# Last projections of layer 0: one key product for the last two token units, scores of heads 0 and 1 beside their maxima, first row of maxima earlier

## The chip, the cores and the metric

The kernel runs as one program on all 8 cores of one Trainium2 chip. Each pair of cores has one of the 4 batch elements, and each core of a pair has half of its 512 latent rows. The cores don't wait for one another. The metric is the device time of one launch, in microseconds (us), taken on the slowest core; smaller is better.

## The reference, cut to what matters

Two layers of cross attention. Layer 0 attends from 512 latents to 1601 context rows and the 512 latents themselves (2113 keys), with 16 heads of 32 channels and a mask over the context rows; an output projection, an RMS norm and a GELU MLP follow. Layer 1 attends from its result to the 1601 context rows with 32 query heads of 16 channels, and ends in a layer norm. The change touches the projections and first scores of layer 0 alone:

```python
h = jnp.concatenate([x, latents], axis=1)                 # 4 x 2113 x 512
q = (latents @ q_w + q_b).reshape(b, k_len, NH, DH)       # 16 heads of 32
kv = (h @ kv_w + kv_b).reshape(b, p + k_len, NH, DH, 2)
kmat, v = (kv[..., 0], kv[..., 1])
attn = jnp.einsum('bkhd,bnhd->bhkn', q, kmat) / DH        # 512 x 2113 a head
attn = jnp.where(full_mask[:, None, None, :], attn, -jnp.inf)
attn = jax.nn.softmax(attn.astype(jnp.float32), axis=-1)
```

## The kernel before, in words

Each core has L = 256 latent rows (QT = 2 tiles of 128) and all N0 = 2113 keys of its batch element (T0 = 17 tiles of 128, the last with 65). A list of items written out by `plan_layer0` sets the order; every engine walks the same list and takes its own items, in the list's order, so an engine never passes an item of its own that waits. An item is a letter with indices:

- U u: the tokens of unit u (TOK = 256 keys, 9 units, the last with 65) are rounded on ScalarE (L748) and the remainder is taken on GpSimd (L673), into one of two slots of `tok`.
- V t: values of key tile t, 12 matmuls with 512 columns on TensorE (L931) into `psB`, bias added on VectorE (L805).
- K g u, Ka g u, Kd g u: keys of head group g (4 heads each, groups 1 to 3) for unit u: 12 matmuls (L894) into a bank of `psR`, the high part by ScalarE (L733), the low part by VectorE (L821). The two parts go to a slot of `tile_c` and from there to device memory by a DMA that ScalarE issues (L701, `keys_out`). Group 0 is made from raw chunks earlier and stays on the chip.
- A h qt c, T h qt c: scores of head h, query tile qt, key chunk c (5 chunks of about 424 keys): one matmul (L943) into a bank of `psR`, and its row maximum by VectorE (L835).
- N h, M h, Ma h: the maxima of head h are joined on VectorE (L843 to L849), transposed by TensorE (L953) and written as two rows of the head's query stack by ScalarE (L753). The exponentials of a head need them.
- B h p, P h p: transposed scores of four key tiles (L968) and their exponential (L772). W h p: product with the values (L982). C, F, G: sums of the probabilities on GpSimd (L682, L688). Q g: queries of group g (L910).

`psR` has NR = 3 banks, handed out in the order of the list among K, A, M and Q (and Y, X, J). Each of them waits until the bank's user three places back in that ring has been read: a K by its Kd, an A by its T, an M by its Ma.

The list has three parts: units 0 to 8 with their values and keys; from unit A_FROM = 5 on, the 20 scores and maxima of heads 0 and 1 spread between them; then ("M", 0), ("Ma", 0); then what `plan_heads0` plans for heads 0 to 15 (a greedy planner with lengths and due times written by hand). The list of scores was cut in shares of an even number of entries, and ("N", 0) stands as one entry in its middle, so that from there on every share ends with an A whose T comes one share later, behind the next K, Ka, Kd.

The SyncE queue copies the query and key rows of heads 0 to 3 into `kst` and `qst` (L617), loads `tile_b` (L650), waits until all keys are stored (L652), and goes on with heads 4 to 15.

In the last units the list of before reads (Ka, Kd for short, behind their K): A1.0.1 U8 V14 T1.0.1 A1.0.2 V15 T1.0.2 A1.0.3 K1.7 Ka Kd T1.0.3 A1.0.4 K2.7 Ka Kd T1.0.4 A1.1.0 K3.7 Ka Kd T1.1.0 A1.1.1 V16 T1.1.1 A1.1.2 K1.8 Ka Kd T1.1.2 A1.1.3 K2.8 Ka Kd T1.1.3 A1.1.4 K3.8 Ka Kd T1.1.4 N1 M0 Ma0 A2.0.0 A2.0.1 M1 T2.0.0 B0.0.

Of the kernel before, what the change touches and what calls it, by code (L numbers as in the profile page):

```python
# [33 lines left out]
F32 = mybir.dt.float32  # L34
F32R = mybir.dt.float32r
I32 = mybir.dt.int32
ACT = mybir.ActivationFunctionType
AX = mybir.AxisListType

P = 128  # L40
B = 4
D = 512
KO = D // P
# [3 lines left out]
L = LAT // SHARE  # L47
QT = L // P
# [14 lines left out]
N0 = S + LAT  # L63
T0 = -(-N0 // P)
TPS = 1024 // L
STEPS0 = -(-T0 // TPS)
FULL0 = T0 // TPS
TOK = 2 * P
KOUT = 4

CH0 = [0, 424, 848, 1272, 1696, N0 + 1]
PR0 = [0, 400, 800, 1200, S, N0]
# [55 lines left out]
def rows(tile, n):  # L128

    return min(P, n - tile * P)  # L130
# [49 lines left out]
def plan_heads0():  # L180
# [25 lines left out]
    def ready(k, x):  # L206

        n = x[0]
        if k in TAKES_BANK and len(ring) >= NR and not done(*ring[len(ring) - NR]):
            return False  # L210
        if k == "A":
            return stack_in(n)
        if k == "T":
            return done("A", *x) and (n < 4 or done("N", n - 2))
        if k == "N":
            return done("T", n, QT - 1, 4) and (n < 3 or done("M", n - 2))
        if k == "M":
            return n < 2 or done("N", n)
        if k == "B":
            i = STEPS0 * n + x[1]  # L220
            return (not n or done("Ma", n)) and (i < 2 or done("P", *steps[i - 2]))
        if k == "P":
            if not done("B", *x):
                return False
            if x[1] == FULL0:
                return n < NLAST0 or (done("X", (n - NLAST0) // 4) and done("Y", (n - NLAST0) // 4))
            f = FULL0 * n + x[1] - NPT0
            return f < 0 or (done("W", *divmod(f, FULL0)) and done("C", *divmod(f // 2, 2)))
        if k == "C":
# [24 lines left out]

    while any(todo.values()):
        busy = True
        while busy:
            busy = False
            for engine, kinds in ENGINES0.items():
# [11 lines left out]
                k = chosen[1]  # L271
# [16 lines left out]
def plan_layer0():  # L288

    keys = [(k, 0, c) for c in FIRST_CHUNKS[1:] for k in ("K", "Ka", "Kd")] + [(k, 0) for k in ("Q", "Qa", "Qd")]  # L290
    first = [("K", 0, 0), ("Ka", 0, 0), ("Kd", 0, 0), ("U", 0), ("I",)]
    a = [(k, h, qt, c) for h in (0, 1) for qt in range(QT) for c in range(5) for k in "AT"]
    a.insert(2 * 5 * QT, ("N", 0))
    a.append(("N", 1))
    units = -(-N0 // TOK)
    for u in range(units):
        if u == 0:
            first += [("S", g) for g in range(1, H0 // 4)]
        first += [("U", u + 1)] * (u + 1 < units)
        share = 3 * KEYS_AT.get(u, 0)  # L300
        first += keys[:share]
        keys = keys[share:]
        work = [[("V", x)] for x in range(2 * u, min(2 * u + 2, T0))]
        work += [[(k, g, u) for k in ("K", "Ka", "Kd")] for g in range(1, H0 // 4)]
        for i, x in enumerate(work):
            first += x
            if u >= A_FROM:
                left = len(work) - i + 5 * (units - 2 - u) + 4 if u + 1 < units else len(work) - i
                share = 2 * -(-len(a) // 2 // left)
                first += a[:share]  # L310
                a = a[share:]
    assert not a and not keys
    first += [("M", 0), ("Ma", 0)]
    return first + plan_heads0()


# [169 lines left out]
def layer0_attention(nc, ctx, ios, keep, sem):  # L486
# [25 lines left out]
    pen = V[:, 6:11, :].rearrange("p a n -> p (a n)")[:, 0:N0 + 1]  # L512
    with ExitStack() as before_scores:
        wvs = before_scores.enter_context(nc.sbuf_tensor("l0_wvs", [P, 2, KO, D], F32R))
        tok = before_scores.enter_context(nc.sbuf_tensor("l0_tok", [P, 2, 2, KO, TOK], F32R))
        wks = before_scores.enter_context(nc.sbuf_tensor("l0_wks", [P, 2, KO - 1, D], F32R))
    pt = sb("pt", [P, NPT0, 1024])
    plast = sb("last_probabilities", [P, NLAST0, L])
# [54 lines left out]
    def unit(u):  # L573

        return min(TOK, N0 - u * TOK)

    def projected_to(item, part):

        if item in to_dram:
            return wv[:, to_dram[item] % KOUT, part * TOK:part * TOK + unit(item[2])].bitcast(F32R)  # L580
        if item[0] == "Q":
            return qhl[:, part, :]
        return {"K": khl, "J": k1}[item[0]][:, part, PR0[item[-1]]:PR0[item[-1] + 1]]

    def width(item):

        return unit(item[2]) if item in to_dram else L if item[0] == "Q" else PR0[item[-1] + 1] - PR0[item[-1]]

    def score_banks(n):

# [73 lines left out]
    def _(pool):  # L664
# [3 lines left out]
        for item in plan:  # L668

            if item[0] == "U":  # L670
                u, n = item[1], unit(item[1])
                pool.wait_ge(s_thi, u + 1)
                pool.tensor_tensor(tok[:, u % 2, 1, :, 0:n], hT[:, :, u * TOK:u * TOK + n], tok[:, u % 2, 0, :, 0:n].bitcast(F32),  # L673
                                   ALU.subtract).then_inc(s_tlo, 1)

            elif item[0] == "C":
# [14 lines left out]
    def _(act):  # L691
# [4 lines left out]
        def keys_out(item):  # L696

            _, g, u = item
            slot = to_dram[item] % KOUT
            act.wait_ge(s_split, kq[item])  # L700
            act.dma_start(later_keys[g - 1, :, :, u * TOK:u * TOK + unit(u)],  # L701
                          wv[:, slot, :].rearrange("p (a n) -> p a n", a=2)[:, :, 0:unit(u)]).then_inc(s_kout[slot], 16)

        sent = 0
        for item in plan:

            if item in to_dram and to_dram[item] > 1 or item == ("M", 0):
                keys_out(stored[sent])
                sent += 1

# [5 lines left out]
            if item in kq_act:  # L716
# [12 lines left out]
                if item in to_dram and to_dram[item] <= KOUT:  # L729
                    act.wait_ge(s_wlo, KO)  # L730
                elif item in to_dram:
                    act.wait_ge(s_kout[to_dram[item] % KOUT], 16 * ((to_dram[item] - 1) // KOUT))
                act.activation(projected_to(item, 0), psM[:, 0:width(item)], ACT.Identity, bias=bias_of(item)).then_inc(s_val, 1)  # L733

            elif item[0] == "S":
# [3 lines left out]
            elif item[0] == "U":  # L739
# [5 lines left out]
                        act.wait_ge(s_early[half], 16)  # L745
                if u >= 2:
                    act.wait_ge(s_m, m_uses[("K", KO - 1, u - 2)])
                act.activation(tok[:, u % 2, 0, :, 0:n], hT[:, :, u * TOK:u * TOK + n], ACT.Copy).then_inc(s_thi, 1)  # L748

            elif item[0] == "Ma":  # L750
                h, at = item[1], ("M", item[1])
# [125 lines left out]
    def _(pe):  # L877
        for item in plan:
# [7 lines left out]
            if item in to_dram:  # L886

                _, g, u = item
                n = unit(u) + unit(u) % 2
                pe.wait_ge(s_wk_lo, g)  # L890
                pe.wait_ge(s_tlo, u + 1)
                for ko in range(KO):
                    for a, c in SPLIT:
                        mm = pe.matmul(psM[:, 0:n], wks[:, a, g - 1, ko * P:(ko + 1) * P], tok[:, u % 2, c, ko, 0:n],  # L894
                                       start=(ko == 0 and a == c), stop=(ko == KO - 1 and (a, c) == SPLIT[-1]))
                mm.then_inc(s_m, 1)
            elif k in ("Q", "K"):
# [22 lines left out]

            elif k == "V":
                t = item[1]
                r = rows(t, N0)
                pe.wait_ge(s_tlo, t // 2 + 1)
                if t >= 4:
                    pe.wait_ge(s_vout, t - 3)
                for ko in range(KO):
                    if t == 0:
                        pe.wait_ge(s_wlo, ko + 1)
                    for a, c in SPLIT:  # L930
                        mm = pe.matmul(psB[0:r, t % 4, :], tok[:, t // 2 % 2, a, ko, t % 2 * P:t % 2 * P + r], wvs[:, c, ko, :],  # L931
                                       start=(ko == 0 and a == c), stop=(ko == KO - 1 and (a, c) == SPLIT[-1]))
                mm.then_inc(s_v, 1)

# [996 lines left out]
```

## Time and profile before

| | |
|---|---|
| median of 3 runs | 566.25 us (563.23 to 568.31) |
| span of the profiled execution, slowest core | 561.0 us (core 6); the other cores 555.7 to 560.4 |
| median of the runs less that span | 5.25 us; the profiled execution has no other time of its own than its span |
| busy in the span | PE 515.0, DVE 381.6, ACT 303.3, POOL 275.2 us |

The span is from the first to the last instruction on a core. PE is TensorE (PEld its weight loads), DVE VectorE, ACT ScalarE, POOL GpSimd, SP SyncE. PE's ends are modelled and busy time counts pipelined matmuls as one stretch, so durations of PE work are best read from start to start.

### The profile page before, as it was taken

The page shows a single profiled execution, that of the slowest core. Times are in us where ns is not written, and L with a number is a line of the kernel's source. Part 1 is how long each engine was busy: PE and PEld are TensorE (multiplying, and loading weights), DVE is VectorE, ACT ScalarE, POOL GpSimd, SP SyncE. Part 2 cuts the span into 40 slices and gives each one's busy share as a digit, 9 for nine tenths or more (in the row PEclk, how much of TensorE's full clock was granted, in tenths as well). Part 3 has the DMA queues.
Part 4 walks back from the last instruction along what each step waited for, and adds up shares of the span by engine and source line. Part 5 has one row for each costly group of instructions (what it writes and reads, how often), then busy time and mean ns, then how long its engine had stood idle before and what let it go on. Part 6 is the DMA issues. An engine that isn't in the chain of part 4 may idle for free. (4 is left out here: it accounts for less than half of the span.)

```text
span 561.0 us, 9958 instructions; the slowest of 8 cores (555.7 to 561.0 us)
## 1 busy us (share of the span) xinstructions
PE 515.0 (92%) x3536; PEld 343.8 (61%) x3536; DVE 381.6 (68%) x1011; ACT 303.3 (54%) x410; POOL 275.2 (49%) x154
## 2 busy tenths in 40 slices
PE   3799999978899999999999989989999999999893
PEld 1688788867567676665488977655454545454331
DVE  0654235435687878762689864888898998998655
ACT  1422221114665756664042233159999899899970
POOL 0311113003897989986122012429769659677411
PEclk9799999996999999999999999969999999999997
DMA  7942179610553535720685735942241340400000
GB/s 192 291 154 73 39 170 198 146 62 10 135 123 86 136 91 129 161 93 3 222 271 182 212 97 75 180 105 32 31 59 16 46 52 9 45 2 1 1 1 37
DMA packets 28158, 55.64 MB, mean 99 GB/s; under 512 B 5597, under 2 KB 17694, under 8 KB 26190
## 3 DMA queue, kind: packets, MB, share of 16 engines
q1 hardware_dynamic: 20190, 47.75, 36.3%
q10 hardware_dynamic: 7920, 7.26, 5.0%
q8 instruction: 28, 0.46, 0.4%
q14 instruction: 20, 0.16, 0.1%
HBM read 36.11 MB, written 7.02 MB: 77 GB/s over the span
## 5 line engine op out<-in xcount | busy, mean ns | idle before, releaser
L1616 DVE CUSTOM_DVE_ANT_0 tile_b<-l_psR,maskN 128x400 f32<-128x400 f32 (+1 forms) x256 | 132.7, 570 | 19.4 <-PE l_psR L1715 18.5
L1531 POOL TENSOR_TENSOR l_pt<-l_pt,l_maskT 128x1024 f32<-128x1024 f32 x50 | 118.0, 2397 | 53.1 <-ACT l_pt L1571 53.1
L835 DVE TENSOR_REDUCE l_acc<-l_psR 128x1 f32<-128x424 f32 (+1 forms) x160 | 87.3, 590 | 26.6 <-PE l_psR L943 26.4
L682 POOL TENSOR_TENSOR l_pair_sums<-l_pt 128x1024 f32<-128x1024 f32 x31 | 73.7, 2381 | 37.9 <-ACT l_pt L772 37.5
L772 ACT ACTIVATE l_pt<-l_psB 128x1024 f32<-128x1024 f32 x64 | 65.6, 1026 | 29.4 <-PE l_psO L982 15.0
L1715 PE MATMUL l_psR<-split_w,qst 64*128 64x400 f32 (+1 forms) x256 | 74.7, 422 | 5.3 <-DVE l_acc L1616 2.7
L1586 ACT ACTIVATE l_pt<-l_pt 128x1024 f32<-128x1024 f32 (+1 forms) x73 | 75.6, 1063 | 1.2 <-POOL l_pt L1531 0.3
L1715 PEld LDWEIGHTS l_psR<-split_w,qst 64*128 64x128 f32 x256 | 38.5, 188 | 58.4 <-DVE l_acc L1616 48.1
L673 POOL TENSOR_TENSOR l_tok<-hT,l_tok 128x1024 fp32r<-128x1024 f32 (+1 forms) x9 | 18.3, 2030 | 86.2 <-ACT l_tok L748 86.2
L943 PE MATMUL l_psR<-l_kst,l_qst 128*128 128x424 f32 (+1 forms) x160 | 53.7, 392 | 6.3 <-issue 3.3
L1768 PE MATMUL l_psO<-l_pt,V 128*32 128x512 f32 (+1 forms) x416 | 58.7, 604 | 0.1
L733 ACT ACTIVATE tile_c<-l_psR,consts 128x256 fp32r<-128x256 f32 (+1 forms) x27 | 12.3, 457 | 81.4 <-PE l_psR L894 78.1
L931 PE MATMUL l_psB<-l_wvs,l_tok 128*128 128x512 f32 (+1 forms) x204 | 52.0, 410 | 4.5 <-DVE l_wvs L794 4.5
L1746 PE MATMUL l_psB<-qst,split_w 64*128 64x512 f32 (+1 forms) x208 | 53.4, 432 | 2.7 <-ACT l_pt L1580 1.2
L1571 ACT ACTIVATE l_pt<-l_psB 128x1024 f32<-128x1024 f32 x50 | 49.7, 1029 | 2.7 <-PE l_psB L1746 2.7
L931 PEld LDWEIGHTS l_psB<-l_wvs,l_tok 128*128 128x128 f32 (+1 forms) x204 | 39.1, 193 | 14.9 <-POOL l_tok L673 5.1
L894 PE MATMUL l_psR<-l_tok,l_wks 128*128 128x256 f32 (+1 forms) x324 | 43.2, 289 | 4.5 <-DVE l_acc L835 4.5
L968 PE MATMUL l_psB<-l_qst,l_kst 128*128 128x256 f32 (+1 forms) x272 | 47.1, 292 | 0.0
L894 PEld LDWEIGHTS l_psR<-l_tok,l_wks 128*128 128x128 f32 x324 | 42.0, 198 | 6.4 <-DVE l_acc L835 5.7
L968 PEld LDWEIGHTS l_psB<-l_qst,l_kst 128*128 128x128 f32 (+1 forms) x272 | 40.0, 190 | 4.7 <-issue 3.1
L943 PEld LDWEIGHTS l_psR<-l_kst,l_qst 128*128 128x128 f32 x160 | 27.6, 193 | 22.4 <-issue 11.5
L1751 PE MATMUL l_psB<-l_maskP,l_place 64*128 64x512 f32 x248 | 38.3, 397 | 0.0
(157 smaller groups left out, 802.5 us busy)
## 6 DMA issues: line engine op xcount, KB each, us to landing
l_kst<-l_later_keys SPq DMA_DIRECT2D x36, 264.1 KB, 4.6
mid_w<-in_w SPq DMA_DIRECT2D x32, 256.0 KB, 3.6
l_later_keys<-tile_c ACTq DMA_DIRECT2D x24, 256.0 KB, 5.1
split_w<-proj SPq DMA_DIRECT2D x48, 100.1 KB, 3.8
l_kst<-proj SPq DMA_DIRECT2D x12, 264.1 KB, 4.7
l_qst<-proj SPq DMA_DIRECT2D x64, 32.0 KB, 2.5
maskN<-in_maskN SPq DMA_DIRECT2D x2, 800.5 KB, 8.6
hT<-in_ctxT SPq DMA_DIRECT2D x2, 800.0 KB, 17.5
```

Of the source, the lines that this page charges most:

```text
L682: pool.tensor_tensor(pair_sums[:, i, :], pt[:, (full - 1) % NPT0, :], pt[:, full % NPT0, :], ALU.add).then_inc(s_pairs, 1)
L772: act.activation(pt[:, full % NPT0, :], score_banks(n), ACT.Exp, scale=1.0 / D0).then_inc(s_exp, 1)
L835: dve.tensor_reduce(acc[:, h % 2, qt, c:c + 1], psR[:, ring[at] % NR, 0:w], AX.X, ALU.max).then_inc(s_red, 1)
L894: mm = pe.matmul(psM[:, 0:n], wks[:, a, g - 1, ko * P:(ko + 1) * P], tok[:, u % 2, c, ko, 0:n], start=(ko == 0 and a == c), stop=(ko == KO ...
L931: mm = pe.matmul(psB[0:r, t % 4, :], tok[:, t // 2 % 2, a, ko, t % 2 * P:t % 2 * P + r], wvs[:, c, ko, :], start=(ko == 0 and a == c), sto ...
L943: pe.matmul(psM[:, 0:CH0[c + 1] - CH0[c]], qst[:, s, qt * P:(qt + 1) * P], kst[:, s, CH0[c]:CH0[c + 1]], start=True, stop=True).then_inc(s ...
L968: mm = pe.matmul(score_banks(n)[0:r, at:at + L], kst[:, s, kt * P:kt * P + r], qst[:, s, :], start=True, stop=True)
L1531: pool.tensor_tensor(probabilities(n, r), probabilities(n, r), mask_of(t, r), ALU.add).then_inc(s_padd, 1)
L1586: act.activation(probabilities(n, r), probabilities(n, r), ACT.Exp).then_inc(s_exp, 1)
L1616: dve.tensor_tensor_reduce(junk[:, n % 2, 0:hi - lo], bank(at)[:, 0:hi - lo], maskN[:, qt % QT, lo:hi], 1.0, -3e38, ALU.add, ALU.max, acc[ ...
L1715: pe.matmul(bank(item)[:, 0:CH1[c + 1] - CH1[c]], qst[half, s, qt * P:(qt + 1) * P], kst[half, p % KSLOTS, CH1[c]:CH1[c + 1]], start=True, ...
L1768: mm = pe.matmul(psO[32 * q:32 * q + 32, :], V1[0:r, x, kv, :], pt[0:r, n % NPT1, 512 * e:512 * e + 512], start=(x < 2), stop=(x >= T1 - 2 ...
```

## The change

1. The list of scores is made of pairs (A with its T; ("N", h) added to the last pair of its head), and shares are whole pairs. The shares are also counted over one unit less.
2. Units 7 and 8 share one key product of 256 + 65 = 321 keys (322 columns) for each group; there is no K g 8 any more. Their tokens lie beside one another in `tok`, and the staging slots of these three products in `tile_c` are 642 elements wide (`staged`).
3. ("M", 0), ("Ma", 0) move from the end of this part to just before ("A", 1, 0, 1), and `plan_heads0` may place ("M", 1) only from its time 150 on.

The list after, from unit 6: U6 V10 A T A T V11 A T A T K1.5 A T A T K2.5 A T A T K3.5 A T U7 V12 A0.1.4 T N0 V13 A1.0.0 T K1.6 M0 Ma0 A1.0.1 T K2.6 A T K3.6 A1.0.3 T U8 V14 A T V15 A T V16 A1.1.1 T K1.7 A T K2.7 A T K3.7 A1.1.4 T N1 A2.0.0 A2.0.1 B0.0 T2.0.0 B0.1 T2.0.1 P0.0 A2.0.2 M1 (each K followed by its Ka, Kd). In the heads, the orders of C, F and G for heads 1 to 5 and of Y 0, M 6 and some neighbours differ; from head 6 on the orders are the same.

```diff
+UNITS0 = -(-N0 // TOK)
...
         if k == "M":
-            return n < 2 or done("N", n)
+            return now >= 150 if n < 2 else done("N", n)
...
-    a = [(k, h, qt, c) for h in (0, 1) for qt in range(QT) for c in range(5) for k in "AT"]
-    a.insert(2 * 5 * QT, ("N", 0))
-    a.append(("N", 1))
+    a = [[(k, h, qt, c) for k in "AT"] for h in (0, 1) for qt in range(QT) for c in range(5)]
+    for h in (0, 1):
+        a[5 * QT * (h + 1) - 1].append(("N", h))
     units = -(-N0 // TOK)
-    for u in range(units):
+    for u in range(units - 1):
...
-        work = [[("V", x)] for x in range(2 * u, min(2 * u + 2, T0))]
+        work = [[("V", x)] for x in range(2 * u, 2 * u + 2 if u + 2 < units else T0)]
...
             if u >= A_FROM:
-                left = len(work) - i + 5 * (units - 2 - u) + 4 if u + 1 < units else len(work) - i
-                share = 2 * -(-len(a) // 2 // left)
-                first += a[:share]
+                left = len(work) - i + 5 * (units - 2 - u) + (u + 2 < units)
+                share = -(-len(a) // left)
+                first += [item for pair in a[:share] for item in pair]
                 a = a[share:]
     assert not a and not keys
-    first += [("M", 0), ("Ma", 0)]
+    at = first.index(("A", 1, 0, 1))
+    first[at:at] = [("M", 0), ("Ma", 0)]
...
-        tok = before_scores.enter_context(nc.sbuf_tensor("l0_tok", [P, 2, 2, KO, TOK], F32R))
+        tok = before_scores.enter_context(nc.sbuf_tensor("l0_tok", [P, 2, KO, 2 * TOK], F32R))
...
+    def tokens(u, part):
+
+        at = (u + UNITS0) % 2 * TOK
+        return tok[:, part, :, at:at + unit(u)]
+
+    def key_width(u):
+
+        return unit(u) if u < UNITS0 - 2 else N0 - u * TOK
+
+    def staged(n):
+
+        wide = 2 * key_width(UNITS0 - 2)
+        at, w = (n % KOUT * 2 * TOK, 2 * TOK) if n <= len(stored) - 3 else ((2, 0, 1)[n - len(stored) + 2] * wide, wide)
+        return at, at + w
+
+    def staged_before(n):
+
+        lo, hi = staged(n)
+        return [m for m in range(max(1, n - 2 * KOUT + 1), n) if staged(m)[0] < hi and lo < staged(m)[1]]
...
-            if item in to_dram and to_dram[item] > 1 or item == ("M", 0):
+            if item in stored[1:-3] + stored[-2:] or item in (("V", T0 - 1), ("N", 1)):
                 keys_out(stored[sent])
                 sent += 1
...
                 elif item in to_dram:
-                    act.wait_ge(s_kout[to_dram[item] % KOUT], 16 * ((to_dram[item] - 1) // KOUT))
+                    for m in staged_before(to_dram[item]):
+                        act.wait_ge(s_kout[m % KOUT], 16 * ((m - 1) // KOUT + 1))
...
-                n = unit(u) + unit(u) % 2
+                n, at = key_width(u) + key_width(u) % 2, (u + UNITS0) % 2 * TOK
                 pe.wait_ge(s_wk_lo, g)
-                pe.wait_ge(s_tlo, u + 1)
+                pe.wait_ge(s_tlo, u + 1 if u < UNITS0 - 2 else UNITS0)
                 for ko in range(KO):
                     for a, c in SPLIT:
-                        mm = pe.matmul(psM[:, 0:n], wks[:, a, g - 1, ko * P:(ko + 1) * P], tok[:, u % 2, c, ko, 0:n],
+                        mm = pe.matmul(psM[:, 0:n], wks[:, a, g - 1, ko * P:(ko + 1) * P], tok[:, c, ko, at:at + n],
```

## Rows read from the trace of the kernel before

**Rows 1.** Cores: span and mean granted TensorE clock of two of the eight

```profile
core 1: 555.7 us, clock 0.970
...
core 6: 561.0 us, clock 0.970
```

**Rows 2.** Windows of 4 us, core 6: busy time of each engine, clock, DMA

```profile
core 6: us, PE busy (x) PEld busy (x) DVE busy (x) ACT busy (x) POOL busy (x), PEclk, DMA share, GB/s
...
100.00:104.00 4.00, 4.00 (x34) 3.95 (x34) 2.33 (x8) 0.95 (x2) 0.00 (x0) 1.00 0.91 216
...
112.00:116.00 4.00, 1.87 (x13) 1.60 (x13) 1.56 (x4) 0.60 (x2) 0.00 (x0) 1.00 0.19 66
...
124.00:128.00 4.00, 3.27 (x17) 2.85 (x18) 0.79 (x2) 0.32 (x1) 0.00 (x0) 0.59 0.14 31
128.00:132.00 4.00, 3.16 (x14) 2.82 (x15) 1.43 (x7) 0.69 (x2) 0.00 (x0) 0.50 0.08 17
132.00:136.00 4.00, 4.00 (x20) 3.71 (x20) 2.31 (x5) 2.60 (x4) 0.52 (x1) 0.63 0.03 6
```

**Rows 3.** Timeline, PE: first score product, then units 6 and 7 (start, us)

```profile
84.85 0.55 PE L943 MATMUL l_psR<-l_kst,l_qst 128*128 128x424 f32 x2
...
104.12 2.93 PE L931 MATMUL l_psB<-l_wvs,l_tok 128*128 128x512 f32 x12
...
106.89 0.36 PE L943 MATMUL l_psR<-l_kst,l_qst 128*128 128x424 f32 x1
...
109.83 0.36 PE L943 MATMUL l_psR<-l_kst,l_qst 128*128 128x424 f32 x1
...
110.03 1.59 PE L894 MATMUL l_psR<-l_tok,l_wks 128*128 128x256 f32 x12
```

**Rows 4.** Timeline, one wait followed from engine to engine

```profile
111.45 0.35 PE L943 MATMUL l_psR<-l_kst,l_qst 128*128 128x418 f32 x1
111.65 0.47 ACT L733 ACTIVATE tile_c<-l_psR,consts 128x256 fp32r<-128x256 f32 x1 [6.70 <-PE l_psR L894]
112.16 0.48 DVE L821 SCALAR_TENSOR_TENSOR tile_c<-l_psR,consts,tile_c 128x256 fp32r<-128x256 f32 x1 [0.94 <-ACT tile_c L733]
112.56 0.59 DVE L835 TENSOR_REDUCE l_acc<-l_psR 128x1 f32<-128x424 f32 x1
...
113.20 1.68 PE L894 MATMUL l_psR<-l_tok,l_wks 128*128 128x256 f32 x12 [1.40 <-DVE l_acc L835]
```

**Rows 5.** Timeline, PE: unit 8 and the step to the heads

```profile
121.20 1.42 PE L894 MATMUL l_psR<-l_tok,l_wks 128*128 128x66 f32 x12
...
122.45 0.45 PE L943 MATMUL l_psR<-l_kst,l_qst 128*128 128x424 f32 x1
...
123.85 2.04 PE L894 MATMUL l_psR<-l_tok,l_wks 128*128 128x66 f32 x12 [0.95 <-DVE l_acc L835]
...
127.13 2.77 PE L894 MATMUL l_psR<-l_tok,l_wks 128*128 128x66 f32 x12 [0.73 <-DVE l_acc L835]
...
129.71 0.57 PE L953 MATMUL l_psR<-identR,l_mz 128*98 128x128 f32 x2
...
131.12 1.07 PE L943 MATMUL l_psR<-l_kst,l_qst 128*128 128x424 f32 x2 [0.84 <-DVE l_acc L835]
...
132.26 2.02 PE L968 MATMUL l_psB<-l_qst,l_kst 128*128 128x256 f32 x8
```

**Rows 6.** Waits from 84 to 145 us: total us, times, longest

```profile
PEld l_psR L894 <- DVE l_acc L835: 5.7, 4, 1.7
```

**Rows 7.** Timeline: head 4's first copy and first score; the page's DMA table

```profile
139.88 1.77 SPq L617 DMA_DIRECT2D l_qst<-proj  x3
...
149.24 0.43 PE L943 MATMUL l_psR<-l_kst,l_qst 128*128 128x424 f32 x1 [2.02 <-issue]
...
l_later_keys<-tile_c ACTq DMA_DIRECT2D x24, 256.0 KB, 5.1
```

**Rows 8.** Window over the heads

```profile
134.00:259.00 125.00, 119.50 (x1113) 82.20 (x1112) 88.29 (x207) 81.97 (x114) 111.25 (x61) 1.00 0.45 107
```

More of the change, by code:

```diff
@@ L291, in plan_layer0 @@
     first = [("K", 0, 0), ("Ka", 0, 0), ("Kd", 0, 0), ("U", 0), ("I",)]
-    a = [(k, h, qt, c) for h in (0, 1) for qt in range(QT) for c in range(5) for k in "AT"]
-    a.insert(2 * 5 * QT, ("N", 0))
-    a.append(("N", 1))
+    a = [[(k, h, qt, c) for k in "AT"] for h in (0, 1) for qt in range(QT) for c in range(5)]
+    for h in (0, 1):
+        a[5 * QT * (h + 1) - 1].append(("N", h))
     units = -(-N0 // TOK)
-    for u in range(units):
+    for u in range(units - 1):
         if u == 0:
             first += [("S", g) for g in range(1, H0 // 4)]
-        first += [("U", u + 1)] * (u + 1 < units)
+        first += [("U", u + 1)]
         share = 3 * KEYS_AT.get(u, 0)
@@ L575, in unit @@
         return min(TOK, N0 - u * TOK)
+    def tokens(u, part):
[10 more added lines that the diff above has]
+        return [m for m in range(max(1, n - 2 * KOUT + 1), n) if staged(m)[0] < hi and lo < staged(m)[1]]
     def projected_to(item, part):
         if item in to_dram:
-            return wv[:, to_dram[item] % KOUT, part * TOK:part * TOK + unit(item[2])].bitcast(F32R)
+            at, w = staged(to_dram[item])[0], key_width(item[2])
+            step = w if item[2] == UNITS0 - 2 else TOK
+            return wv.rearrange("p a n -> p (a n)")[:, at + part * step:at + part * step + w].bitcast(F32R)
         if item[0] == "Q":
@@ L585, in width @@
     def width(item):
-        return unit(item[2]) if item in to_dram else L if item[0] == "Q" else PR0[item[-1] + 1] - PR0[item[-1]]
+        return key_width(item[2]) if item in to_dram else L if item[0] == "Q" else PR0[item[-1] + 1] - PR0[item[-1]]
     def score_banks(n):
@@ L672, in _ @@
                 pool.wait_ge(s_thi, u + 1)
-                pool.tensor_tensor(tok[:, u % 2, 1, :, 0:n], hT[:, :, u * TOK:u * TOK + n], tok[:, u % 2, 0, :, 0:n].bitcast(F32),
+                pool.tensor_tensor(tokens(u, 1), hT[:, :, u * TOK:u * TOK + n], tokens(u, 0).bitcast(F32),
                                    ALU.subtract).then_inc(s_tlo, 1)
@@ L698, in keys_out @@
             _, g, u = item
-            slot = to_dram[item] % KOUT
+            lo, hi = staged(to_dram[item])
             act.wait_ge(s_split, kq[item])
-            act.dma_start(later_keys[g - 1, :, :, u * TOK:u * TOK + unit(u)],
-                          wv[:, slot, :].rearrange("p (a n) -> p a n", a=2)[:, :, 0:unit(u)]).then_inc(s_kout[slot], 16)
+            act.dma_start(later_keys[g - 1, :, :, u * TOK:u * TOK + key_width(u)],
+                          wv.rearrange("p a n -> p (a n)")[:, lo:hi].rearrange("p (a n) -> p a n", a=2)[:, :, 0:key_width(u)])\
+               .then_inc(s_kout[to_dram[item] % KOUT], 16)
         sent = 0
         for item in plan:
-            if item in to_dram and to_dram[item] > 1 or item == ("M", 0):
+            if item in stored[1:-3] + stored[-2:] or item in (("V", T0 - 1), ("N", 1)):
                 keys_out(stored[sent])
@@ L747, in _ @@
                     act.wait_ge(s_m, m_uses[("K", KO - 1, u - 2)])
-                act.activation(tok[:, u % 2, 0, :, 0:n], hT[:, :, u * TOK:u * TOK + n], ACT.Copy).then_inc(s_thi, 1)
+                act.activation(tokens(u, 0), hT[:, :, u * TOK:u * TOK + n], ACT.Copy).then_inc(s_thi, 1)
             elif item[0] == "Ma":
@@ L922, in _ @@
                 t = item[1]
-                r = rows(t, N0)
+                r, at = rows(t, N0), (t // 2 + UNITS0) % 2 * TOK + t % 2 * P
                 pe.wait_ge(s_tlo, t // 2 + 1)
@@ L930, in _ @@
                     for a, c in SPLIT:
-                        mm = pe.matmul(psB[0:r, t % 4, :], tok[:, t // 2 % 2, a, ko, t % 2 * P:t % 2 * P + r], wvs[:, c, ko, :],
+                        mm = pe.matmul(psB[0:r, t % 4, :], tok[:, a, ko, at:at + r], wvs[:, c, ko, :],
                                        start=(ko == 0 and a == c), stop=(ko == KO - 1 and (a, c) == SPLIT[-1]))
```

## Prediction, made before the result was known

> **What bounds the kernel now.** I read the spans of the cores first. They lie between 555.7 and 561.0 us at equal clocks, and every core does the same work, so one core, the slowest, can stand for all [rows 1]. Then the page's slices, and from them windows of 4 us over the last projections. The reader is to see three states there. Up to 104 us TensorE is busy all the time. From 112 us it is idle for up to half of a window, though the DMA share is small, and VectorE, ScalarE and GpSimd are idle for most of it: nobody is a bound, so the order of waits is. And from 124 to 136 us the granted clock is 0.5 to 0.63 of full speed, that is, the engine spends most of that time at 1.2 GHz instead of 2.4 GHz, just behind the stretch with the idle time [rows 2].
>
> The waits say who: in this stretch TensorE's weight loads for the key products waited 5.7 us, 4 times, for the row maximum on VectorE [rows 6]. The timeline shows why. The product K 2 7 takes a bank whose last user was the score A 1 0 3, so it needs T 1 0 3. That T stands behind Kd 1 7 in VectorE's order. So the next product can't start until the last one has gone through ScalarE (111.65), VectorE (112.16, until 112.64) and then one maximum (112.56, until 113.15): 113.20 [rows 4]. It could have started one score after 111.45.
>
> From the first score (84.85) to the first transposed score B 0 0 (132.26) are 47.41 us [rows 3, 5]. Behind B 0 0 the heads follow, where TensorE is busy 119.50 of 125 us, GpSimd 111.25 [rows 8]: a chain of full engines without fixed dates, which starts when B 0 0 starts. So the end moves as B 0 0 moves, unless something in it does not.
>
> **Prices from start to start.** At full clock: a score A 0.20 us (109.83 to 110.03), a values product V 2.77 us (104.12 to 106.89) [rows 3]; a key product of 256 columns 1.42 us (110.03 to 111.45) [rows 3, 4]; one of 66 columns 1.25 us (121.20 to 122.45) [rows 5]. So the 66 columns cost 88% of what 256 cost. The transposition M, I put at 0.27 us, two small matmuls of the kind that took 0.57 us at the low clock [rows 5].
>
> **Check on the kernel before.** In the 47.41 us lie 22 A (4.4), V 11 to V 16 (16.6), 9 wide K (12.8), 3 narrow K (3.75) and 2 M (0.54): 38.1 us. The other 9.3 us are idle time and low clock. Idle, from start to start: K 2 7 1.55 (113.20 less 111.65), K 3 7 the same, K 2 8 1.2 (123.85 less 122.65), K 3 8 and A 2 0 0 about 1.0 each (131.12 less 129.71 is 1.4, of which M 0 has 0.4 at the low clock), 6.3 in sum; the low clock about 3, of which K 3 8 alone has 1.33: 127.13 to 129.71 [rows 5] is 2.58 where 1.25 would do. The sum closes, so I use the same prices for after.
>
> **The change, part by part.**
>
> 1. *Scores beside their maxima.* T then stands ahead of the next Kd. K 2 7's wait is for a T that ends long before. Gone: the five stalls, 6.3 us. But in unit 5 the new shares put two scores, not one, between key products, so that the third place back in the ring is then the last key product itself. K 2 5 and K 3 5 wait for Kd 1 5 and Kd 2 5. By [rows 4] a Kd ends 1.19 us after the following A could start (111.45 to 112.64), and a bank is taken 0.05 us later; two scores fill 0.40 of the 1.24. New stalls: 0.84 each. Elsewhere one A lies between K's and I find no stall.
>
> 2. *One product for units 7 and 8.* 322 columns aren't in the trace. Bounds: the 256 columns of 1.42 and the 512 of 2.77; in between on a straight line 1.77 us. I take that, since 322 is nearer to 256. It replaces 1.42 + 1.25 = 2.67, so 0.90 saved three times, 2.7 us (bounds 3.75 and a loss of 0.3). Three Ka, three Kd and three stores are gone; they cost TensorE nothing but in the ring, and the wider Ka and Kd are longer by 0.06 and 0.07 us by their shapes. V 16 now stands ahead of the keys, and needs the tokens of unit 8, whose rounding (one operation on ScalarE, one on GpSimd, both idle there) starts right behind K 3 6, beside V 14 and V 15, 5.5 us: hidden. The last store is of 321 KB instead of 65 KB, and its issue (about 0.5 us of ScalarE's queue, ahead of P 0 0) waits for Kd 3 7; that is done before B 0 0 ends, so nothing is queued behind it that could run. A store of 256 KB landed after 5.1 us, and the SyncE queue goes on to head 4 only when all have landed. Head 4's first copy went out at 139.88, 7.6 us after B 0 0, once Q 1 was split [rows 7]. The last store would land some 6.5 us after B 0 0. So it is hidden with 1 us to spare; without that cover each us of it would be an us for the keys of head 4.
>
>    By the Trainium skill (TensorE: Matmul & The Clock Gate, Back-to-back issue gap) a matmul of N columns is spaced N/2.4 + 2.5 ns. That would make the wide product an estimated 1.64 us and the gain 0.4 us larger. The row of 256 columns (1.42 us for 12, 118 ns each, where the rule has 109) is above it, and I stay with the rows.
>
> 3. *M 0 earlier.* It leaves the end, where it held 0.3 us, and costs 0.27 in unit 6, even. It adds one place to the ring there: K 2 6 has to wait for Kd 1 6, with M and A (0.47) to fill 1.24: stall 0.77. N 0 is done a whole V before, and Ma 0 on ScalarE (0.4 us) stands between Ka 1 6 and Ka 2 6, where it is idle. What it buys: B 0 0 needs no row at the end. M 1 moves behind B 0 0: 0.27 us less ahead of it, and behind it in the gap where TensorE waits for exponentials anyway. A 2 0 1 waits for Kd 3 7 with two scores to fill 1.24 + 0.13: 0.97.
>
> 4. *Low clock.* It fell behind a stretch with stalls of 1.0 to 1.6 us at every product. Of these only gaps of 0.8 to 1.0 remain, one or two between long V's. I take it that the clock stays up: the 3 us are gone.
>
> 5. *The heads.* The changed places of C, F and G in heads 1 to 5 leave GpSimd's sum as it is. Y 0 comes later in TensorE's order and G 4 waits for it. I put this at nothing, with 1.5 us either way, about the length of one such addition.
>
> **Sum.** After: 22 A 4.40 + 6 V 16.62 + 6 K of 256 8.52 + 3 wide K 5.31 + M 0.27 = 35.12, stalls 0.84 + 0.84 + 0.77 + 0.97 = 3.42: B 0 0 comes 38.5 us after the first score, not 47.4. Saved 8.9 us: stalls 6.3 less 3.4, the product 2.7, M 1 0.3, clock 3. The profiled execution's span of 561.0 us would be 552.1; the median, 5.25 us above it, goes from 566.25 to 557.4 us.
>
> **Rivals.**
>
> - *The clock falls all the same.* Four stalls of 0.8 to 1.0 us remain, three of them within 15 us. For it: in the trace the clock fell though no single gap was over 1.6 us. The Trainium skill (TensorE: Matmul & The Clock Gate, A second HAM failure mode: psum-queue depth-cycling) tells of a kernel that cycled through PSUM banks and idled briefly between groups of matmuls, whose clock went up and down; by that rule, the trace agrees. Against it: from 132 us on TensorE recovered as soon as it was full, and with V's of 2.77 us between, the remaining idle share is 9% (3.4 of 38.5), where it was near half from 112 to 116 us [rows 2]. Price: 10.6 us at half speed like before, but with full work, loses 5.3: gain 3.6, time 562.7.
> - *The gain is given back in the heads.* The last store is late or the new order of GpSimd's sums holds up the exponentials: GpSimd has only 14 of 125 us idle [rows 8]. Two late exponentials a head in heads 1 to 5 at 1 us each, or a store 3 us late, take 3 to 6 of the 8.9: 562.
> - *Slower: the wide product is slow.* A 66-column matmul costs 1.58 ns a column (1.25 us / 12 / 66), a 256-column one 0.46. If what makes the first slow held for the 322 as well, because it is the tail beyond 256 or the operand that runs across two slots of `tok`, a product would take 322 x 1.58 x 12 = 6.1 us, three 18.3, 13.0 more than in my sum: 4.1 slower, 570.4. It decides from 4.7 us for a product on, where the 8.9 are eaten. Against it: scores of 424 columns cost 0.20 us each, 0.47 ns a column.
> - *It doesn't do what it says.* If the ring still bound the last products, K 2 7 and K 3 7 would stall as before: 3 us of the gain missing. By the lists in the diff I see no way to it, and leave it to the case above.
>
> **How the numbers follow.** My forecast (gain 7 to 11): 0.73. Clock falls: 0.12. Given back in the heads: 0.10. Slower: 0.05. The time is that of the forecast, 557.4. Its own bounds are the wide product (from 1.1 more gained to 3 lost), the heads (1.5 either way), and the runs of before, which lie 2.5 us to either side of their median. With both middle rivals at 562 to 563, I take 552.5 to 563. About 1%, 5.7 us, is what a measurement of this kernel can tell from no change. Faster by over 1% is the forecast and a little of the rivals, 0.77; within 1% 0.18; slower 0.05.
>
> **What would show it.** Right: from the first L943 to the first L968 38 to 39 us on every core; no wait of L894 for L835; four waits for L821, under 1 us each; 12 matmuls of 322 columns in about 1.8 us, three times; clock 1.00 throughout; from B 0 0 to the end the same time as before, within 1.5 us. Wrong: a clock under 0.9 in a window between 84 and 125 us, a product over 2 us, a first wait of head 4 longer than the 2.02 us that it has already [rows 7], or later exponentials in heads 1 to 5.

## Result and profile after

| | before | changed |
|---|---|---|
| median of 4 runs | 565.32 us | 556.02 us |
| ratio, 95% interval | | 0.984 (0.981 to 0.987) |
| span of the profiled execution, slowest core | 561.0 us (core 6) | 553.3 us (core 2) |
| median span of the 8 cores | 558.3 us | 550.6 us |

By these medians the change makes the kernel 9.3 us (1.6%) faster, by the median span of the cores 7.7 us; forecast were 557.4 us and 8.9 us less. In some runs of any of these kernels the cores of a die work at a lower clock and the time is longer, so the ratios and the times of the experiments below leave such runs out (among those of the changed kernel it is one, of 588.3 us; the other three have a median of 555.1), and e3 to e9 have no ratio, because they ran once or the runs of the kernel before beside them were disturbed. The chain from the first score to the first transposed score is 39.0 us on every core, against 47.4 on core 6 before [rows 3, 5]. The timeline of TensorE in the changed kernel, core 2 (start, duration, engine; L920 key products, L969 scores, L957 values, L979 the row of maxima, L994 transposed scores, L936 the queries of group 1), its parts that answer to [rows 3 to 5]:

```profile
86.44 0.55 PE L969 MATMUL l_psR<-l_kst,l_qst 128*128 128x424 f32 x2
...
91.44 0.59 PE L969 MATMUL l_psR<-l_kst,l_qst 128*128 128x418 f32 x2
91.64 0.47 ACT L759 ACTIVATE tile_c<-l_psR,consts 128x256 fp32r<-128x256 f32 x1 [5.91 <-PE l_psR L920]
92.15 0.48 DVE L847 SCALAR_TENSOR_TENSOR tile_c<-l_psR,consts,tile_c 128x256 fp32r<-128x256 f32 x1 [0.63 <-ACT tile_c L759]
...
92.69 1.70 PE L920 MATMUL l_psR<-l_tok,l_wks 128*128 128x256 f32 x12 [0.66 <-DVE tile_c L847]
...
104.49 0.31 PE L979 MATMUL l_psR<-identR,l_mz 128*98 128x128 f32 x2
104.64 0.41 PE L969 MATMUL l_psR<-l_kst,l_qst 128*128 128x424 f32 x1
...
105.74 1.70 PE L920 MATMUL l_psR<-l_tok,l_wks 128*128 128x256 f32 x12 [0.70 <-DVE tile_c L847]
...
118.02 1.94 PE L920 MATMUL l_psR<-l_tok,l_wks 128*128 128x322 f32 x12
...
119.80 0.35 PE L969 MATMUL l_psR<-l_kst,l_qst 128*128 128x424 f32 x1
119.98 1.94 PE L920 MATMUL l_psR<-l_tok,l_wks 128*128 128x322 f32 x12
...
123.73 0.55 PE L969 MATMUL l_psR<-l_kst,l_qst 128*128 128x418 f32 x2
...
125.10 0.46 PE L969 MATMUL l_psR<-l_kst,l_qst 128*128 128x424 f32 x1 [0.82 <-DVE tile_c L847]
125.40 1.10 PE L994 MATMUL l_psB<-l_qst,l_kst 128*128 128x256 f32 x8
...
129.03 1.99 PE L936 MATMUL l_psR<-hT,tile_a 128*128 128x256 f32 x8
```

The reader is to see two things. The long stalls of [rows 4] are gone at the wide products: 118.02, one score at 119.80, the next product at 119.98. And the new short stalls stand where the ring of three banks puts them: K 2 5 starts at 92.69, 0.85 us after the two scores ahead of it could have let it, because the split of the product before (L847, 92.15 to 92.63) holds its bank. K 2 6 behind the moved row (105.74) and A 2 0 1 (125.10) are the same case. The waits of 84 to 135 us say it in sums: no key product waits for L861, the maximum, any more as in [rows 6], and these waits for the split are left (they count from where the weight load could have started, so they are a little longer than the stalls from start to start, 0.84 to 0.97 us):

```profile
PEld l_psR L920 <- DVE tile_c L847: 3.0, 3, 1.1
...
PEld l_psR L969 <- DVE tile_c L847: 1.2, 1, 1.2
```

The clock is 1.00 throughout (windows of core 2, columns as in [rows 2]):

```profile
84.00:124.00 40.00, 37.95 (x215) 32.68 (x213) 19.45 (x39) 7.05 (x14) 5.11 (x3) 1.00 0.54 138
124.00:132.00 8.00, 7.05 (x45) 5.73 (x47) 6.15 (x15) 5.46 (x8) 3.91 (x2) 1.00 0.25 84
132.00:250.00 118.00, 114.33 (x1083) 77.60 (x1084) 84.65 (x201) 77.67 (x108) 107.50 (x60) 1.00 0.48 114
```

### The profile page after: what moved, and what is told of

Same layout as the page of the kernel before. It is cut to its first block and busy times, and to the rows that moved or that the text cites. A ratio compares the mean times of both kernels' runs of the same rounds, so it can differ in the third digit from the quotient of the medians.

```text
span 553.3 us, 9874 instructions; the slowest of 8 cores (548.0 to 553.3 us)
## 1 busy us (share of the span) xinstructions
PE 509.8 (92%) x3500; PEld 338.2 (61%) x3500; DVE 381.0 (69%) x1008; ACT 302.1 (55%) x407; POOL 275.5 (50%) x154
## 5 line engine op out<-in xcount | busy, mean ns | idle before, releaser
L861 DVE TENSOR_REDUCE l_acc<-l_psR 128x1 f32<-128x424 f32 (+1 forms) x160 | 87.2, 590 | 22.1 <-PE l_psR L969 21.6
L969 PE MATMUL l_psR<-l_kst,l_qst 128*128 128x424 f32 (+1 forms) x160 | 52.5, 385 | 4.6 <-issue 1.7
L957 PE MATMUL l_psB<-l_wvs,l_tok 128*128 128x512 f32 (+1 forms) x204 | 52.2, 411 | 4.5 <-DVE l_wvs L820 4.5
L957 PEld LDWEIGHTS l_psB<-l_wvs,l_tok 128*128 128x128 f32 (+1 forms) x204 | 39.2, 193 | 15.0 <-POOL l_tok L697 5.1
L994 PE MATMUL l_psB<-l_qst,l_kst 128*128 128x256 f32 (+1 forms) x272 | 46.3, 287 | 0.0
L994 PEld LDWEIGHTS l_psB<-l_qst,l_kst 128*128 128x128 f32 (+1 forms) x272 | 39.2, 185 | 4.7 <-issue 3.1
L920 PE MATMUL l_psR<-l_tok,l_wks 128*128 128x256 f32 (+1 forms) x288 | 38.1, 287 | 2.0 <-DVE tile_c L847 2.0
L969 PEld LDWEIGHTS l_psR<-l_kst,l_qst 128*128 128x128 f32 x160 | 27.0, 188 | 21.2 <-issue 10.2
L920 PEld LDWEIGHTS l_psR<-l_tok,l_wks 128*128 128x128 f32 x288 | 37.0, 191 | 3.5 <-DVE tile_c L847 3.0
```

Source lines behind the costliest of these rows:

```text
L861: dve.tensor_reduce(acc[:, h % 2, qt, c:c + 1], psR[:, ring[at] % NR, 0:w], AX.X, ALU.max).then_inc(s_red, 1)
L957: mm = pe.matmul(psB[0:r, t % 4, :], tok[:, a, ko, at:at + r], wvs[:, c, ko, :], start=(ko == 0 and a == c), stop=(ko == KO - 1 and (a, c) ...
L969: pe.matmul(psM[:, 0:CH0[c + 1] - CH0[c]], qst[:, s, qt * P:(qt + 1) * P], kst[:, s, CH0[c]:CH0[c + 1]], start=True, stop=True).then_inc(s ...
L994: mm = pe.matmul(score_banks(n)[0:r, at:at + L], kst[:, s, kt * P:kt * P + r], qst[:, s, :], start=True, stop=True)
```

## The experiments

I compare every kernel in four stretches: from the first score to the first transposed score ("stretch", equal within 0.1 us on the cores of every kernel but the two in which the clock fell inside it: 46.9 to 47.5 before, 39.6 to 40.5 in e1), from there to the last transposed score ("heads"), from there to the end ("rest"), and the whole span; medians of the 8 cores of one profiled execution, in us. "To Q 1" is the first part of the heads, from the first transposed score to the first product of the queries of group 1, which is equal to 0.03 us on all cores of a kernel wherever the clock does not fall near it. "Low" is the time that a core spent at 1.2 GHz between 104 and 136 us. Heads differ by 1.5 to 5 us from core to core, and the rest is about 302 or 303.7 on a core; why, no run here was made to tell.

| kernel | stretch | heads | of them to Q 1 | rest | span | low |
|---|---|---|---|---|---|---|
| before | 47.2 | 123.0 | 4.3 to 4.7 | 303.7 | 558.3 | 10.2 |
| changed | 39.0 | 123.7 | 3.6 | 303.1 | 550.6 | 0 |
| changed, again (e6) | 39.0 | 122.9 | 3.6 | 302.2 | 550.1 | 0 |
| e1: pairs alone | 40.1 | 122.9 | 4.3 to 4.9 | 303.8 | 552.3 | 6.8 |
| e2: wide product alone | 45.9 | 122.6 | 3.3; 4.4 where low | 302.1 | 556.2 | 3.4 on 4 cores |
| e3: changed, row late | 38.9 | 122.2 | 3.3 | 302.2 | 548.9 | 0 |
| e4: changed, old orders in the heads | 40.0 | 123.0 | 3.3; 4.4 where low | 302.1 | 550.1 | 3.4 on 5 cores |
| e7: before, narrow products padded | 45.9 | 121.6 | 3.3 | 302.2 | 555.1 | 0 |
| e8: pairs alone, padded | 39.8 | 121.2 | 3.3 | 302.1 | 549.1 | 0 |
| e8 again (e12) | 39.8 | 121.7 | 3.3 | 302.1 | 548.8 | 0 |
| e9: changed, wide product cut | 41.8 | 122.4 | 3.6 | 302.3 | 552.4 | 0 |
| e5: scores spread by hand | 35.7 | 123.7 | 4.5 | 303.6 | 547.4 | 0 |
| e5 again (e11) | 35.7 | 124.1 | 4.5 | 302.4 | 547.2 | 0 |
| e10: e5 with old orders in the heads | 35.7 | 122.9 | 4.6 | 302.2 | 546.8 | 0 |

Behind 136 us the clock fell once more on a few single cores, for 3.4 us each, between 137 and 150 us: on one core each of e2, e5, e5 again and e10, and on two of e12. Each time these cores have the longest heads of their run, 123.3 to 126.8 us. Which of the two brought the other is not shown, and other cores have heads as long without it (126.4 on core 6 before).

**e1, the pairs alone.** On the kernel before:

```diff
+    a = [[(k, h, qt, c) for k in "AT"] for h in (0, 1) for qt in range(QT) for c in range(5)]
...
-                share = 2 * -(-len(a) // 2 // left)
-                first += a[:share]
+                share = -(-len(a) // left)
+                first += [item for pair in a[:share] for item in pair]
```

> Part 1 alone on the kernel before: every T right behind its A, shares in whole pairs; unit 8 keeps its own three key products and M 0 stays at the end. My theory (the stalls come from T standing behind the next Kd, and the low clock from the stalls): no wait of a key product for a row maximum, granted clock 1.00 from 84 us to the heads, first score to first transposed score 39.3 us instead of 47.4, of which stalls 1.1; so most of the whole gain, 8.1 us, from this part. The time about 557.5. Rival (the clock would fall anyway, for instance because of the narrow products of 66 columns): the same stalls gone, but the clock near 0.5 behind unit 8, stretch 42 us, gain 5 to 6.

Measured: 556.7 us, ratio 0.987 (0.984 to 0.990); stretch 40.1. The stalls are gone, and with them most of the 47.4. But the clock fell all the same, on all 8 cores. Windows and TensorE's timeline of core 1:

```profile
120.00:124.00 4.00, 4.00 (x35) 3.93 (x33) 2.21 (x6) 0.64 (x2) 0.00 (x0) 1.00 0.18 54
124.00:128.00 4.00, 4.00 (x20) 3.22 (x20) 2.89 (x10) 1.07 (x3) 0.00 (x0) 0.60 0.18 37
128.00:132.00 4.00, 4.00 (x19) 3.89 (x19) 2.10 (x4) 2.79 (x3) 1.60 (x1) 0.55 0.00 0
```

```profile
120.43 1.42 PE L894 MATMUL l_psR<-l_tok,l_wks 128*128 128x66 f32 x12
121.69 0.43 PE L943 MATMUL l_psR<-l_kst,l_qst 128*128 128x424 f32 x1
121.96 1.42 PE L894 MATMUL l_psR<-l_tok,l_wks 128*128 128x66 f32 x12
...
123.50 1.43 PE L894 MATMUL l_psR<-l_tok,l_wks 128*128 128x66 f32 x12
124.75 0.67 PE L943 MATMUL l_psR<-l_kst,l_qst 128*128 128x418 f32 x1
```

TensorE is not idle here from 84 us on, and still the clock is at half speed from about 125 us on (the score at 124.75 takes 0.67 instead of 0.36). What it did before are the three products of 66 columns; on the other cores the clock fell inside the third of them. The rival was right on the clock, my theory on the stalls. The time alone would not have shown that: it is near the 557.5 us that my theory gave.

**e2, the wide product alone.** The list of scores as before, everything else of part 2.

> Part 2 alone: one key product for units 7 and 8, with the list of scores cut as before (T one share behind its A after the middle entry) and M 0 at the end. My theory: the product saves 0.9 us three times, but the stalls stay, 1.55 to 1.7 us at five places and twice 0.84 in unit 5, and the clock falls again: first to first transposed score 45.5 us at full clock, 46 to 49 with a fall; gain 0 to 2 us. Rival (the product is what matters, and fewer products also keep the clock up): 42 us or less, gain over 5.

Measured: 561.7 us, ratio 0.998 (0.994 to 1.001): no difference. Stretch 45.9 on all cores, near the 45.5 of my theory; the rival, 42 or less, is out. What the product saves goes to the two new stalls of unit 5 (0.85 us each) and to longer waits at the wide products (125.59 less 123.91, 1.7 us). The kernel has the most idle time of all of them just there, and yet on core 3 the clock stays up (L919 key products, L968 scores):

```profile
124.00:128.00 4.00, 2.30 (x14) 1.93 (x13) 1.06 (x2) 0.78 (x2) 0.00 (x0) 1.00 0.23 82
```

```profile
123.71 0.35 PE L968 MATMUL l_psR<-l_kst,l_qst 128*128 128x424 f32 x1
125.59 2.04 PE L919 MATMUL l_psR<-l_tok,l_wks 128*128 128x322 f32 x12 [1.52 <-DVE l_acc L860]
```

Half of its cores had 3.4 us at half speed, from just behind the start of B 0 0 on; so had five cores of e4, just behind the stalls of A 2 0 1 (0.8 us) and M 1 (0.7). There the clock fell behind stalls close together and without a narrow product, then, but only on some cores and for a third of the time of before. No run was made to separate the stalls from the rest of the work there; e3, with a stall of 1.0 us among its last scores there, kept the clock up on all cores.

**e7 and e8, the narrow products padded.** One line, on the kernel before and on e1. The products of unit 8 stream 256 columns instead of 66; the added ones multiply what unit 6 left in the slot, and nobody reads them.

```diff
-                n = unit(u) + unit(u) % 2
+                n = TOK
```

> The kernel before with one edit: the three key products of unit 8 stream 256 columns instead of 66 (the further columns are what unit 6 left in the slot; their results are never read). All stalls stay. The prediction's reading (the clock falls because TensorE idles between the last products): the clock falls as before, stretch 48 us. The rival, raised by the runs with one part each (the clock fell without any idle time while the narrow products were there, and stayed up with more idle time when they were gone): clock 1.00 all through, three products of 1.42 us, stretch 45.5 us against 47.4, so 1.5 to 3 us faster than before although it streams more columns.

> Part 1 alone (no stalls) with the same padding to 256 columns. If narrow products bring the clock down: clock 1.00, stretch 39.8 us (40.1 with the narrow ones), and the heads' start to the first product of their queries 3.6 us instead of more. If they don't: clock 0.55 to 0.6 for about 10 us behind unit 8 as without the padding, stretch 40.5.

Measured: stretch 45.9 and 39.8, the clock at 1.00 on all cores of both, as the rival had it; my reading of the clock is out. Windows and TensorE's timeline of e7, core 3: the five stalls of before are all there (the one ahead of 123.75 is 1.2 us, as before). The last row is the first product of the queries; below it is that of core 6 before:

```profile
112.00:116.00 4.00, 1.87 (x13) 1.60 (x13) 1.72 (x4) 0.47 (x1) 0.00 (x0) 1.00 0.19 66
...
124.00:128.00 4.00, 2.96 (x24) 2.68 (x24) 0.79 (x2) 0.32 (x1) 0.00 (x0) 1.00 0.17 37
128.00:132.00 4.00, 2.88 (x21) 2.26 (x19) 2.52 (x9) 1.88 (x4) 0.00 (x0) 1.00 0.08 17
```

```profile
120.92 1.60 PE L894 MATMUL l_psR<-l_tok,l_wks 128*128 128x256 f32 x12
...
123.75 1.69 PE L894 MATMUL l_psR<-l_tok,l_wks 128*128 128x256 f32 x12 [1.05 <-DVE l_acc L835]
...
130.47 1.15 PE L968 MATMUL l_psB<-l_qst,l_kst 128*128 128x256 f32 x8
...
133.78 1.89 PE L910 MATMUL l_psR<-hT,tile_a 128*128 128x256 f32 x8
```

```profile
136.60 1.89 PE L910 MATMUL l_psR<-hT,tile_a 128*128 128x256 f32 x8
```

So 190 columns more in each of 36 matmuls make the kernel faster. From the first score to Q 1, where the cores agree within 0.3 us, it is 51.7 us before (51.5 to 51.8) and 49.2 in e7: 1.3 of it in the stretch, and 1.0 to 1.4 between B 0 0 and Q 1, where the low clock of before still went on (136.60 less 132.26 [rows 5], against 133.78 less 130.47). The median span went from 558.3 to 555.1. e8 is as fast as the changed kernel by its span, without a wide product. Its heads, 121.2, were the shortest of all, so I ran it again:

> Scores in pairs with the unit 8 products padded to 256 columns, again and timed: stretch 39.8 us, clock 1.00. Open is whether this kernel is as fast as the changed one, although it has three more key products: its heads took 121.2 us (median of cores) against 122.9 to 124.1 in the runs with the wide product. If a small last store or the old order of the heads makes that, it is 121 to 121.7 again and the ratio to the kernel before 0.982 to 0.984, like the changed kernel's. If it was scatter, 122.5 to 123.5, and the ratio 0.986.

Measured (e12): 555.3 us, ratio 0.986 (0.983 to 0.989), heads 121.7, span 548.8. The heads came out as the first expectation had them, the ratio as the second; the interval holds both ratios and does not set this kernel apart from the changed one.

**e9, the wide product cut in two**, 256 and 66 columns into the same bank:

```diff
+                for lo, hi in ((0, TOK), (TOK, n))[0:2 if n > TOK else 1]:
                     for ko in range(KO):
```

> The changed kernel with its three wide products cut again into 256 and 66 columns, in the same bank and the same place in the list; stalls as in the changed kernel. If narrow products bring the clock down: granted clock near 0.5 to 0.6 for some 10 us from about the third of them on, stretch 41.4 us from the columns alone and about 42 with the low clock. If the order of the work had kept the clock up: clock 1.00 and 41.4.

Measured: 557.59 us in one run, stretch 41.8, clock 1.00 on all cores. Core 7 (L921 key products of both widths, L970 scores):

```profile
117.55 2.85 PE L921 MATMUL l_psR<-l_tok,l_wks 128*128 128x256 f32 x24
120.23 0.44 PE L970 MATMUL l_psR<-l_kst,l_qst 128*128 128x424 f32 x1
```

So 66-column matmuls with 256-column ones between them did not bring the clock down; neither of the two expectations had the reason, though the second had the clock. A product cut in two takes 2.68 us (117.55 to 120.23), the wide one 1.78. Three times this difference, and 0.1 us more for each of the two scores between them, is the 2.9 us by which the stretch is longer.

**e3 and e4, the row of maxima.** e3 is the changed kernel with M 0 at the end and the heads planned as before; e4 moves M 0 but lets the planner place M 1 at once, so the heads keep the old orders.

```diff
-            return now >= 150 if n < 2 else done("N", n)
+            return n < 2 or done("N", n)
...
-    at = first.index(("A", 1, 0, 1))
-    first[at:at] = [("M", 0), ("Ma", 0)]
+    first += [("M", 0), ("Ma", 0)]
```

The first two of these lines are the whole edit of e4.

> The changed kernel with M 0, Ma 0 back at the end and M 1 back ahead of B 0 0 (heads planned as before). My theory: the stall of K 2 6 (0.9 us) goes, and instead M 0, M 1 and their waits stand ahead of B 0 0: stretch 38.9 us against 39.0, so moving the row is worth nothing (within 0.3). Rival: the row on the way to the first exponentials costs 1 us or more there.

> The changed kernel with M 0 early, but the planner of the heads free to place M 1 at once, so that the orders of all engines in heads 1 to 15 are those of the kernel before. My theory: stretch 39.9 us (M 1 waits 0.8 us ahead of B 0 0); the heads themselves, first to last transposed score, took 122.9 us before (median of 8 cores) and 123.7 after; if the new order of GpSimd's sums costs that 0.8, they are back at 122.9 here. Rival: 123.7 here too, and the difference comes from the earlier start or from chance.

Measured: 553.66 and 555.77 us in one run each, stretch 38.9 and 40.0, heads 122.2 and 123.0. Moving the row is worth nothing in the stretch (38.9 against 39.0), and moving M 0 alone, without M 1 behind B 0 0, costs 1 us. Behind B 0 0 the moved M 1 costs 0.3 us (3.6 us to Q 1 against 3.3 in e3). So the row is not even but a small loss as far as Q 1. On the heads e4 decides nothing: five of its cores had the low clock there, and the other three took 120.9 to 121.7, less than either expectation.

**e5 and e10, a better list.** e5 gives each place its number of pairs by hand, so that exactly one score lies between two key products and M 0 has no key product near it; e10 also lowers the planner's bound for M 1 from 150 to 100, which brings back the old orders in the heads.

```diff
+SHARES = (2, 2, 1, 1, 1, 2, 2, 1, 1, 1, 2, 1, 1, 1, 1, 0)
...
-                share = -(-len(a) // left)
+                share = SHARES[len(taken)]
...
-    at = first.index(("A", 1, 0, 1))
+    at = first.index(("V", 15))
...
-            if item in stored[1:-3] + stored[-2:] or item in (("V", T0 - 1), ("N", 1)):
+            if item in stored[1:-3] + stored[-2:] or item in (("V", T0 - 1), ("A", 2, 0, 0)):
```

The last line issues the last store of keys 1.3 us later against B 0 0.

> The changed kernel with its scores spread by hand: two behind each V where there are V's and exactly one between two key products, M 0 between V 14 and V 15, no score behind the last key product. By the prices of the prediction the four stalls (0.85, 0.84, 0.90, 0.97) shrink to one of 0.5 at K 2 6, and the stretch from first score to first transposed score is 35.9 us instead of 39.0: 3 us faster than the changed kernel, 552 to 553, if the heads start as fast and the last store of keys, now later against B 0 0, still lands before head 4's copies are due. Rival: the heads have another date (the store, head 4's copies, GpSimd) and give 1 to 3 us of it back.

> The changed kernel itself, as control on the same chip as the run with spread scores: ratio to the kernel before 0.984, stretch 39.0 us on every core.

> The kernel with spread scores, and the planner's bound for M 1 at 100 instead of 150: M 1 stands between B 0 0 and B 0 1, and all orders of C, F, G, Y and the rest in the heads are again those of the kernel before. Stretch 35.7 us as with spread scores. If the changed order of heads 1 to 5 costs the 0.7 us by which the heads' medians differ (122.8 over the runs with the old order, 123.4 with the new one), the heads take 122.7 to 123 and the kernel is 0.5 to 1 us faster than with spread scores alone, about 3 us faster than the changed kernel. Rival: that difference is scatter (single cores lie between 121 and 126), and the two are equal.

> The kernel with spread scores again, on the same chip as the one above: stretch 35.7 us, heads 123.7 if that median is its own and not scatter.

Measured: e5 553.0 us and the changed kernel beside it 554.74; e10 552.19, ratio 0.980 (0.976 to 0.984), and e5 again beside it 552.4, ratio 0.981 (0.976 to 0.986). The stretch was 35.7 each time, 3.3 us less than in the changed kernel; the one stall left is K 2 6, by 0.5 us (timeline of e10, core 6; L924 key products):

```profile
103.79 0.35 PE L973 MATMUL l_psR<-l_kst,l_qst 128*128 128x424 f32 x1
104.52 1.69 PE L924 MATMUL l_psR<-l_tok,l_wks 128*128 128x256 f32 x12 [0.38 <-DVE l_acc L865]
...
123.27 0.63 PE L998 MATMUL l_psB<-l_qst,l_kst 128*128 128x256 f32 x4
```

By the median span, e5 and e10 are 3 to 4 us below the changed kernel. e5 is 1.7 us below it in the times taken beside one another. The gain does not reach the end whole: from B 0 0 to Q 1 they take 4.5 and 4.6 us instead of 3.6, so that of 3.3 us 2.3 to 2.4 are left at Q 1. So the rival of e5 was right in part, though not by the store: it landed 5.1 to 5.8 us behind B 0 0, and head 4's first copy went out at 7.8 to 7.9. That the old orders make e10 faster than e5 as a whole is not shown: the device times, 552.2 and 552.4 us, are the same.

## Why the prediction held, and the step that failed

**The time and the stretch.** Forecast were 557.4 us and a stretch of 38.5, measured 556.02 and 39.0. The 0.4 us in the stretch (38.54 and 38.96) are in the rows: the three key products that start behind a stall take 1.54 us instead of 1.42 (92.69 to 94.23), 0.4 in sum, and the stalls are 0.85, 0.84, 0.90 and 0.97, 3.56 instead of 3.42; against it M 0 took 0.15 instead of 0.27 (104.49 to 104.64). That the total comes out so near is in part luck. The sum lets everything behind B 0 0 stand; measured, the way from there to Q 1 is 0.7 us shorter (4.34 on core 6 before, 3.63 after), the heads behind it are some 1 us longer (below), and the two nearly cancel.

**Scores beside their maxima: right.** From e7 to e8, both at full clock, the pairs alone take 45.9 to 39.8, 6.1 us; I had 6.3. The two new stalls of unit 5 that I read off the ring are there, to 0.01 us.

**The wide product: right.** 118.02 to 119.80 is 1.78 us; I had 1.77 from the straight line. The Trainium skill (TensorE: Matmul & The Clock Gate, Back-to-back issue gap) gives the formula, by which I estimated 1.64, for an isolated matmul; for this stream, each matmul with its weight load, it was 8% short. The last store did not hold up head 4 either, and had more to spare than my 1 us: it landed 2.3 to 4.5 us behind B 0 0 on the cores of the changed kernel and of e6, where I had 6.5. The copy went out at 7.0 on all of them; in e3, with the same wide store but M 1 ahead of B 0 0, at 6.6 as in e8 with the small one. Core 2 of the changed kernel, from its list of DMA issues (KB each, median us to landing) and from SyncE's timeline:

```profile
l_later_keys<-tile_c ACTq DMA_DIRECT2D x3, 321.0 KB, 4.2
```

```profile
132.41 1.78 SPq L641 DMA_DIRECT2D l_qst<-proj  x3
```

**The row of maxima: even in the stretch, as forecast** (e3), but 0.3 us dearer from there to Q 1, where I had M 1 in a gap that costs nothing.

**Low clock: the step that failed.** The prediction put it "behind a stretch with stalls of 1.0 to 1.6 us at every product" and took it that it was gone because the stalls were gone. e1 has no stalls and the low clock; e7 has all the stalls and none. It is the run of narrow products in unit 8 that did it in the kernel before, and part 2 of the change took it away, not part 1. I got the right sum because both parts are in the change; for part 1 alone I would have promised 1.00. The size was right, 3 us, but not all of it lies ahead of B 0 0. By e7 it is 51.7 less 49.2 as far as Q 1, and 0.5 for three products that are 0.17 longer: 3.0 us, of which 1.8 ahead of B 0 0 and some 1.2 behind it.

By this the first rival was also weighed on wrong ground. The Trainium skill (TensorE: Matmul & The Clock Gate, A second HAM failure mode: psum-queue depth-cycling) lets brief idle times between groups of matmuls bring the clock down. The runs agree for four cores of e2 and five of e4, and disagree for e7, where five stalls of over 1 us left it up, and for e1, where it fell with none.

**The heads: a loss that the prediction put at nothing.** From B 0 0 to the end it is 428.7 us before (core 6) and 427.9 after (core 2), within my 1.5 us. But with the low clock gone they are 0.7 to 1.1 us shorter as far as Q 1, and by the medians the heads are not shorter at all (123.0 before; 123.7 and 122.9). So something behind Q 1 became slower. From Q 1 on the low clock plays no part (but for the single cores named above, which I leave out here). From there to the last transposed score the five runs with the new orders of C, F and G (changed, e6, e9, e5, e11) take 118.7 to 120.1 us by their medians, the nine with the old ones, by theirs, 117.8 to 118.9. The nearest pair is e10 against e5 and e11, which differ in the planner's bound alone: 118.3 against 119.1 and 119.6. So by the medians the new orders cost about 1 us, though single runs of the two kinds overlap, and with the 0.3 us to Q 1 that makes part 3 of the change a small loss; e3, without it, has a median span 1.2 to 1.7 us below the changed kernel's, in one run. The device times are too few to confirm it. The wide last store is not the cause: it landed in time, and e3 has it too. Which of the moved items is stays open.

## What to carry to other kernels

Where engines take their items from one list, look which item stands between a bank's release and its user: an entry of another kind in a list that is cut by twos moved every release behind the next product and cost 6 us. Count the ring of buffers by hand after such a change, since two users of one kind in a row make the next stall. And before you put a low clock down to the idle time beside it, make a kernel that has the one without the other.

## What the hardware showed that I had not expected

In two kernels, on every core, the granted clock went to 1.2 GHz at a run of products of twelve 66-column matmuls with one score between them: inside or right behind the second product in the kernel before, with TensorE idle for 30% of the 12 us ahead of 124 us (8.45 us busy, core 6), and inside or right behind the third in e1, with no idle time at all. It stayed at 2.4 GHz there in the same two kernels once these matmuls had 256 columns (e7, e8), and also where a 256-column product stood ahead of each 66-column one (e9, one run). A 66-column matmul costs 104 ns from start to start and a 256-column one 118 ns, so padding cost 0.17 us a product, 0.5 in all, and gave back 3.0 us: as far as Q 1 the kernel is 2.5 us shorter.
